# Gated delta rule with two layer norms on one core: decay matrix from broadcast row sums, masked in the exponent, output weights loaded per head

## What was changed

Row sums of g, cumulated over a chunk, are made once ahead of the slots, rounded to a coarse grid (`ghi`), written to DRAM (`g_rows`) and broadcast to all partitions, 256 KB for one item, one slot or more ahead of use. GpSimd adds a mask of 0 and -1e30 to them, and ScalarE takes the exponential unit by unit, with minus the column's sum as bias. The fine rest of the sums (`glo`) enters by two further columns of the item's scales, in `nk` and `eq`. The TensorE multiply by `gt` of each slot and GpSimd's mask of the q half go. The output weights, loaded in one piece ahead of the slots before, are loaded per head.

```diff
-NSC = 5
+NSC = 7
+SHIFT = 12288.0
+NEVER = -1e30
...
 # SyncE, ahead of the slots
-            sp.dma_start(wo[:], wout).then_inc(in_wo, 16)
+            sp.dma_start(wo[:], wout[0]).then_inc(in_wo, 16)
...
+            sp.wait_ge(pre_d, 17)
+            sp.dma_start(g_rows[0:ITEMS * U].rearrange("(c p) i -> p c i", p=P), grows).then_inc(rows_via, 16)
+            sp.dma_start(g_rows[ITEMS * U:], grows[0:(AHEAD + 1) * U, 0]).then_inc(rows_via, 16)
+            sp.wait_ge(rows_via, 32)
+
+            def log_decays(m, ring):
+
+                sp.dma_start(gr[:, ring], g_rows[bass.ts(m, U)].rearrange("u i -> (u i)").unsqueeze(0).broadcast_to([P, U * P])).then_inc(rows_in, 16)
+
+            log_decays(0, 0)
...
 # SyncE, at the start of a slot
+                wait(sp, g_gm, masked_m)
+                sp.wait_ge(rows_in, rows_m)
+                log_decays(t + AHEAD + 1, r % 2)
...
 # TensorE, ahead of the slots
-            pe.wait_ge(pre_d, 14)
-            for n, tri in enumerate((le, gt, ones)):
-                last = nc.tensor.matmul(ps[2 + n][:], tri, gall.rearrange("p a b -> p (a b)"), start=True, stop=True)
+            pe.wait_ge(pre_d, 13)
+            flat = lambda v: v.rearrange("p a b -> p (a b)")
+            nc.tensor.matmul(ps[2][:], le, flat(ghi), start=True, stop=True).then_inc(pre_p, 1)
+            for c in range(ITEMS * U // P):
+                last = nc.tensor.matmul(ps[6][:, c * P:(c + 1) * P], flat(ghi)[:, c * P:(c + 1) * P], le, start=True, stop=True)
             last.then_inc(pre_p, 1)
+            nc.tensor.matmul(ps[3][:], gt, flat(gall), start=True, stop=False)
+            nc.tensor.matmul(ps[3][:], le, flat(glo), start=False, stop=True)
+            nc.tensor.matmul(ps[4][:], ones, flat(gall), start=True, stop=True)
+            nc.tensor.matmul(ps[5][:], le, flat(glo), start=True, stop=True).then_inc(pre_p, 1)
...
 # TensorE, in a slot
-                if not steady:
-                    wait(pe, a_dec, m1)
...
-                    pe.wait_ge(a_dec, m1)
...
-                    pe.wait_ge(g_pm, m3 + 1)
...
-                pe.wait_ge(g_le, m1 + 1)
-                nc.tensor.matmul(bank(19), gt, gle[:].rearrange("p u i -> p (u i)"), start=True, stop=True).then_inc(p_d, 1)
...
+                    if r == 1:
+
+                        pe.wait_ge(in_wo, loop[0] * 16 + 32)
...
 # ScalarE, in a slot
+                if steady and r == 1:
+
+
+                    with act.If(loop[1] < 1):
+                        act.wait_ge(p_wo, m3)
+                        act.dma_start(wo[:], wout[loop[0]]).then_inc(in_wo, 16)
...
-                act.wait_ge(p_d, m1 + 1)
+                act.wait_ge(g_gm, m1 + 1)
+                act.wait_ge(d_si, m1 + 1)
                 wait(act, d_mp, 4 * m1)
-                nc.scalar.activation(dec[:], bank(19, U, P), ACT.Exp).then_inc(a_dec, 1)
+                for u in range(U):
+                    nc.scalar.activation(dec[:, u], gm[:, u], ACT.Exp, bias=si[:, r1, 0, u:u + 1]).then_inc(a_dec, 1)
...
 # VectorE, ahead of the slots
+            dve.wait_ge(pre_d, 10)
+            step(nc.vector.tensor_scalar(ghi, gall, SHIFT, None, ALU.add))
+            dve.wait_ge(pre_d, 11)
+            step(nc.vector.tensor_scalar(ghi, ghi, SHIFT, None, ALU.subtract))
+            dve.wait_ge(pre_d, 12)
+            step(nc.vector.tensor_tensor(glo, gall, ghi, ALU.subtract))
...
 # VectorE, in a slot
-                    nc.vector.tensor_scalar(eq[:], tq[:, r3, NB:2 * NB], 4 * RMS_EPS * 4 * P, None, ALU.mult).then_inc(d_eq, 1)
+                    nc.vector.scalar_tensor_tensor(by_batch(eq[:]), bc(tq[:, r3, NB:2 * NB], 2, NV), 4 * RMS_EPS * 4 * P,
+                                                   by_batch(si[:, r3, 6, :]), ALU.mult, ALU.mult).then_inc(d_eq, 1)
...
-                nc.vector.tensor_tensor(vt[:, r1].rearrange("p (b v) d -> p b (v d)", b=NB), bank(18, NB, 2 * P),
-                                        bc(nk[:], 2, 2 * P), ALU.mult).then_inc(d_vt, 1)
+                nc.vector.tensor_tensor(vt[:, r1], bank(18, U, P), bc(nk[:], 2, P), ALU.mult).then_inc(d_vt, 1)
...
-                dve.wait_ge(a_dec, m1 + 1)
+                dve.wait_ge(a_dec, 4 * (m1 + 1))
...
 # GpSimd, in a slot
-                pool.wait_ge(d_si, m1 + 1)
-                wait(pool, p_d, m1)
-                nc.gpsimd.tensor_tensor(gle[:], bc(si[:, r1, 0, :], 2, P), bc(le, 1, U), ALU.mult).then_inc(g_le, 1)
+                pool.wait_ge(rows_in, 16 * (m1 + 1))
+                wait(pool, a_dec, 4 * m1)
+                nc.gpsimd.tensor_tensor(gm[:], gr[:, (r + 1) % 2].rearrange("p (u i) -> p u i", u=U), bc(never, 1, U),
+                                        ALU.add).then_inc(g_gm, 1)
...
-                    nc.gpsimd.tensor_tensor(mp[:, rb, :, 1, :], mp[:, rb, :, 1, :], bc(le, 1, U), ALU.mult).then_inc(g_pm, 1)
...
                 pool.wait_ge(d_tq, m1 + 1)
+                nc.gpsimd.tensor_tensor(by_batch(nkr[:]), bc(tq[:, r1, 0:NB], 2, NV), by_batch(half[:]), ALU.pow).then_inc(g_nkr, 1)
+                pool.wait_ge(g_nkr, m1 + 1)
                 wait(pool, d_vt, m1)
-                nc.gpsimd.tensor_tensor(nk[:], tq[:, r1, 0:NB], half[:, 0:NB], ALU.pow).then_inc(g_nk, 1)
+                nc.gpsimd.tensor_tensor(nk[:], nkr[:], si[:, r1, 5, :], ALU.mult).then_inc(g_nk, 1)
```

More of the change, by code:

```diff
@@ L59 @@
 LN_EPS = 1e-5
-C_ID, C_LE, C_GT, C_ONE, C_OFF, C_LOW, C_END = (
-    0, P, 2 * P, 3 * P, 4 * P, 5 * P, 5 * P + BLK * BLK)
+C_ID, C_LE, C_GT, C_ONE, C_OFF, C_NEG, C_LOW, C_END = (
+    0, P, 2 * P, 3 * P, 4 * P, 5 * P, 6 * P, 6 * P + BLK * BLK)
 def build(nc, xwin, xtok, wall, wab, dtb, alog, normw, wout, fw, fscale, fbias, const, out):
@@ L76, in build @@
         wh = sb("wh", [P, WSLOT])
-        wo = sb("wo", [P, KH + 1, NV, HID])
+        wo = sb("wo", [P, NV, HID])
         cst = sb("cst", [P, C_END])
@@ L84, in build @@
         ones, off = cst[:, C_ONE:C_ONE + P], cst[:, C_OFF:C_OFF + P]
+        never = cst[:, C_NEG:C_NEG + P]
         kq = sb("kq", [P, RING, NB, 2, P])
@@ L99, in build @@
         gall = early[:, 3072:3584].rearrange("p (m u) -> p m u", u=U)
+        ghi, glo = (early[:, 512 * n:512 * (n + 1)].rearrange("p (m u) -> p m u", u=U) for n in (1, 4))
+        grows = early[:, 1024:1536].rearrange("p (c i) -> p c i", i=P)
         nega = early[:, 3584:3584 + NVH]
@@ L106, in build @@
         vch = sb("vch", [P, NB, NV, P])
-        gle = sb("gle", [P, U, P])
+        gr = sb("gr", [P, 2, U * P])
+        gm = sb("gm", [P, U, P])
         dec = sb("dec", [P, U, P])
@@ L113, in build @@
         wk = sb("wk", [P, U])
-        nk = sb("nk", [P, NB])
+        nk = sb("nk", [P, U])
+        nkr = sb("nkr", [P, U])
         half = sb("half", [P, U])
@@ L127, in build @@
             "l (a i) -> l a i", a=BLK)[:, :, 0:BLK]
+        g_rows = nc.dram_tensor("g_rows", ((ITEMS + AHEAD + 1) * U, P), F32).ap()
         from_lanes = nc.dram_tensor("from_lanes", (NBLK, 2, U, BLK, BLK), F32).ap()
@@ L133, in build @@
         og = sb("og", [P, U, P])
-        eq = sb("eq", [P, NB])
+        eq = sb("eq", [P, U])
         sso, var, rstd = sb("sso", [P, U]), sb("var", [P, U]), sb("rstd", [P, U])
@@ L146, in build @@
         in_x, in_w, in_c, in_wo = sem("in_x"), sem("in_w"), sem("in_c"), sem("in_wo")
-        in_acc, lanes_in, lanes_via, blocks_out, blocks_via, outs = (
-            sem(n) for n in "in_acc lanes_in lanes_via blocks_out blocks_via outs".split())
+        in_acc, lanes_in, lanes_via, blocks_out, blocks_via, outs, rows_via, rows_in = (
+            sem(n) for n in "in_acc lanes_in lanes_via blocks_out blocks_via outs rows_via rows_in".split())
         (p_k, p_q, p_v0, p_v1, p_z, p_ks, p_qs, p_n, p_nt, p_n2, p_v1m, p_v2m, p_v3m, p_v4m, p_y, p_py,
-         p_up, p_qkt, p_vt, p_d, p_kk, p_ot, p_wo) = (sem("pe_" + n) for n in (
-            "k q v0 v1 z ks qs n nt n2 inv1 inv2 inv3 inv4 y py up qkt vt d kk ot wo").split())
+         p_up, p_qkt, p_vt, p_kk, p_ot, p_wo) = (sem("pe_" + n) for n in (
+            "k q v0 v1 z ks qs n nt n2 inv1 inv2 inv3 inv4 y py up qkt vt kk ot wo").split())
         a_tap, a_thz, a_thkq, a_thv, a_n, a_nt, a_n2, a_o1, a_y, a_ss, a_sso, a_dec = (
@@ L160, in build @@
         d_tap = [sem(f"dve_tap_{n}") for n in ("k", "q", "v0", "v1")]
-        g_le, g_off, g_pm, g_blk, g_nk, g_rstd, g_step = (
-            sem("pool_" + n) for n in "le off p blk nk rstd step".split())
+        g_gm, g_off, g_blk, g_nkr, g_nk, g_rstd, g_step = (
+            sem("pool_" + n) for n in "gm off blk nkr nk rstd step".split())
         pre, pre_a, pre_d, pre_p = sem("pre"), sem("pre_act"), sem("pre_dve"), sem("pre_pe")
@@ L225, in _ @@
             sp.dma_start(acc[:, 0], xtok[:, NC - 1]).then_inc(in_acc, 16)
+            sp.wait_ge(pre_d, 17)
[5 more added lines that the diff above has]
+            log_decays(0, 0)
             registers = []
-            count_step = (4, 16, 1, 16 * NBLK, 16, 32, 1)
+            count_step = (4, 16, 1, 16 * NBLK, 16, 32, 1, 1, 16)
```

(54 more changed lines are left out.)

## The program it belongs to

```python
# HID 256, 16 key heads, 32 value heads, head size 128, B 2, S 1024; all float32
beta = sigmoid(b);  g = -exp(A_log) * softplus(a + dt_bias)      # one g per value head and position
def step(state, inp):                                             # scanned over the positions
    q_t, k_t, v_t, g_t, b_t = inp
    state = state * exp(g_t)
    delta = (v_t - einsum('bhkv,bhk->bhv', state, k_t)) * b_t
    state = state + k_t[..., None] * delta[..., None, :]
    return state, einsum('bhkv,bhk->bhv', state, q_t)
core_n = core * rsqrt(mean(core * core, -1) + EPS) * norm_w * silu(z)
attn = einsum('bsv,hv->bsh', core_n, Wout)
x = layernorm(x + attn);  x = layernorm(x + (x @ (weight * scale[:, None]).T + bias))
```

## Baseline

| what | us |
|---|---|
| median of 3 runs | 2748.31 |
| span of the profiled execution | 2745.0 |
| TensorE busy | 2678.9 (98%) |
| VectorE busy | 2430.3 (89%) |
| GpSimd busy | 1966.5 (72%) |
| ScalarE busy | 1263.6 (46%) |
| one slot: from one VectorE copy `si` (1400.82) to the next (1420.97) | 20.15 |
| `m_rows<-mp`, 256 KB, issue to landing | 2.2 |
| `lanes<-m_rows`, 32 KB, issue to landing | 1.9 |
| DMA traffic, mean | 30 GB/s |
| granted TensorE clock | 0.992 of full speed |

### One profiled run, no edit

How to read it: one execution, slowest core, us unless ns; L and a number is a source line. 1 busy time by engine, 2 the same in 40 slices (tenths; PEclk the granted TensorE clock), 3 DMA queues, 4 the chain that set the end, 5 groups by cost and what they waited for, 6 DMA issues and landing times.

```text
span 2745.0 us, 63884 instructions
## 1 busy us (share of the span) xinstructions
PE 2678.9 (98%) x17468; PEld 2438.2 (89%) x17468; DVE 2430.3 (89%) x5849; ACT 1263.6 (46%) x4166; POOL 1966.5 (72%) x4696
## 2 busy tenths in 40 slices
PE   4899999999999999999999999999999999999996
PEld 3799999999999999999999999999999999999995
DVE  4799899898998999989989899899998998989988
ACT  2344444444444444454444444444445444444442
POOL 0777777777777777777777777777777777777774
PEclk9899999999999999999999999999999999999998
DMA  4111010111111111111101011010110111111111
GB/s 169 20 36 20 19 36 19 33 22 30 24 20 30 25 30 23 20 30 24 31 19 36 19 24 31 19 36 19 35 21 19 36 19 30 25 30 24 20 30 37
DMA packets 301545, 81.59 MB, mean 30 GB/s; under 512 B 221464, under 2 KB 298584, under 8 KB 301144
## 3 DMA queue, kind: packets, MB, share of 16 engines
q1 hardware_dynamic: 299224, 68.68, 11.5%
q10 hardware_dynamic: 2304, 12.72, 1.4%
HBM read 36.68 MB, written 44.63 MB: 30 GB/s over the span
## 4 chain that ended last, share of the span: by engine, by line
PE 95%; DVE 2%; POOL 1%; issue 1%; DMA 1%; ACT 0%; SPq 0%; POOLq 0%; DVEq 0%
PE bank L315 38%; PE bank L321 17%; PE bank L451 8%; PE bank L327 8%; PE bank L384 8%; PE bank L426 4%; PE bank L423 4%; PE bank L443 2%; PE bank L415 2%; PE bank L409 2%; PE bank L419 2%; PE bank L294 1%; DMA nw<-normw 0%; DVE acc L791 0%; POOL prod L864 0%
## 5 line engine op out<-in xcount | busy, mean ns | idle before, releaser
L864 POOL TENSOR_TENSOR prod<-lanes,tl 32x14 f32<-32x14 f32 (+6 forms) x1820 | 549.2, 302 | 142.5
L868 POOL TENSOR_TENSOR tl<-tl,prod 32x14 f32<-32x14 f32 (+6 forms) x1820 | 490.4, 269 | 142.6 <-POOL prod L864 0.2
L321 PE MATMUL bank<-xw,wh 128*128 (+1 forms) x2096 | 509.9, 386 | 9.3 <-DVE vt L736 6.5
L836 POOL TENSOR_TENSOR gle<-si,cst 128x512 f32<-128x512 f32 x131 | 136.4, 1041 | 428.8 <-DVE si L672 428.8
L321 PEld LDWEIGHTS bank<-xw,wh 128*128 128x128 f32 x2096 | 379.3, 191 | 63.2 <-issue 9.7
L315 PEld LDWEIGHTS bank<-v,n 128*128 128x128 f32 x3072 | 402.8, 191 | 21.6
L315 PE MATMUL bank<-v,n 128*128 128x128 f32 x3072 | 404.6, 275 | 0.0
L658 DVE SCALAR_TENSOR_TENSOR ckq<-bank,wh,ckq 128x256 f32<-128x256 f32 x786 | 365.6, 479 | 12.2 <-ACT ckq L517 2.6
L658 DVE SCALAR_TENSOR_TENSOR cv<-bank,wh,cv 128x256 f32<-128x256 f32 x786 | 342.3, 477 | 4.7
L531 ACT ACTIVATE os<-bank,si 128x128 f32<-128x128 f32 x512 | 146.4, 368 | 338.2 <-PE bank L327 338.2
L522 ACT ACTIVATE n<-bank 128x512 f32<-128x512 f32 x258 | 153.0, 593 | 320.0 <-PE bank L315 320.0
(11 more groups left out here) (114 smaller groups left out, 5891.6 us busy)
## 6 DMA issues: line engine op xcount, KB each, us to landing
m_rows<-mp SPq DMA_DIRECT2D x130, 256.0 KB, 2.2
tu<-from_lanes SPq DMA_DIRECT2D x1032, 8.0 KB, 1.7
wh<-wall ACTq DMA_DIRECT2D x16, 776.0 KB, 4.3
from_lanes<-tl SPq DMA_DIRECT2D x258, 32.0 KB
wo<-wout SPq DMA_DIRECT2D x1, 4352.0 KB, 22.1
lanes<-m_rows SPq DMA_DIRECT2D x130, 32.0 KB, 1.9
xw<-xwin SPq DMA_DIRECT2D x1, 2882.0 KB, 9.3
out<-acc SPq DMA_DIRECT2D x8, 256.0 KB, 2.3
```

What stands on the lines that cost most here:

```text
L321: last = nc.tensor.matmul(bank(g, NB, WIN), w[:, n, k, :], xw[:, cx, k, :, :], start=k == 0, stop=k == KT - 1)
L864: nc.gpsimd.tensor_tensor(part, bc(lanes[:, j, j + 1:], 2, j), bc(tl[:, 0, j, 0:j], 1, n), ALU.mult).then_inc(g_step, 1)
L868: nc.gpsimd.tensor_tensor(tl[:, 0, j + 1:, 0:j], tl[:, 0, j + 1:, 0:j], part, ALU.subtract).then_inc(g_step, 1)
```

## A guess before measuring

TensorE was taken as the bound before, GpSimd or VectorE after, at 19.6 to 19.9 us a slot. A gain of 0.3 to 0.4 us in 131 slots, some 50 us, less perhaps 5 us preparation, gave 2700 us (2655 to 2738).

## On the chip

Slower: a run takes 0.53% more time than it did.

The changed kernel took 2761.25 us (median, 2758.54 to 2768.36) against 2747.74 us for the kernel before on the same chip: a ratio of 1.0053, 95% interval 1.0039 to 1.0067. It is slower by half a per cent. The profiled executions have spans of 2766.5 and 2745.0 us; that of the changed kernel is the longest of its four runs (2768.36 us).

A forecast was written before the change was run, and what follows sets the result against it.

The forecast's parts named there:

- TensorE bounds the slots, and the multiply is worth 0.86 us there: TensorE bounds every 20.15 us slot; if it stayed the bound, dropping the gt multiply gave back 113 us in 131 slots.
- GpSimd takes over as the bound, at 19.8 us for the round, 19.9 with hops: Round through mp, transfers, inversion, nk and vt: 19.8 us summed, 19.9 with hops; GpSimd or VectorE then bounds the slot.
- GpSimd waits no longer for si, so the inversion starts as soon as lanes land: On GpSimd ahead of the inversion: one mask and a wait for si of 3.3 us a slot go.
- VectorE's own round is about 19.6 us: VectorE's round per slot, with only some 0.53 us standing still for TensorE: about 19.6 us, which allows some 70 us.
- Preparation costs about 5 us: The preparation added ahead of the slots costs perhaps 5 us.
- The exponentials, the broadcast and the weights lie beside the path: ScalarE's four exponentials, the 256 KB broadcast and the loads of weights lie beside the path; no size given.
- The strongest way to the other side: Inversion shifted against VectorE's work or later lanes: round through nk 20.3 us, kernel about 2770 us; chance of slower 0.07.

## Review

### Why the prediction was wrong

The kernel was forecast at 2700 us, faster with a chance of 0.87; it is slower by 0.5%. **The main cause is a round through GpSimd: mp goes through two transfers to the inversion, GpSimd then makes nk, and VectorE needs nk for vt and then mp. The change lengthened this round from 20.03 to 20.35 us (one slot of each trace), beyond the slot that TensorE had set; the mean slot went from 20.27 to 20.40 us.** With nk made as before, and nothing else undone, the kernel took 2728.35 us in place of 2761.25: the 0.6 us more that GpSimd spends on nk (1.02 + 0.08 + 0.20 us in place of 0.69) turn a gain into a loss.

- *TensorE bounds the slots, and the multiply is worth 0.86 us there.* TensorE was busy 98% of the span, but the multiply was worth little: the kernel before without it, and with nothing else changed, took 2732.3 us, 15.1 us less than the kernel before measured beside it (2747.36 us), where 0.86 us in 131 slots would be 113 us. In the kernel before the round through GpSimd was already 20.03 us in the slot of 20.15 us: 4.90 from the end of mp to the inversion, 12.12 for the inversion, 0.66 to the end of nk at 1417.39, 0.10 for the hop, 2.25 from vt's start at 1417.61 to mp's end. The 4.90 us are not the transfers. lanes, issued at 1401.93 and 1.9 us on the way, had landed 0.8 us before the inversion started at 1404.61; GpSimd came to it only after gle, moff (its masked copy of mp's k half) and its mask of mp's q half, which all stand behind VectorE's si. Rows of that slot:

```profile
1401.15 1.04 POOL L836 TENSOR_TENSOR gle<-si,cst 128x512 f32<-128x512 f32 x1 [3.19 <-DVE si L672]
...
1401.93 0.32 SPq L259 DMA_DIRECT2D lanes<-m_rows  x1
1402.15 1.28 POOL L840 TENSOR_TENSOR moff<-mp,cst 128x512 f32<-128x512 f32 x1
...
1403.38 1.28 POOL L842 TENSOR_TENSOR mp<-mp,cst 128x512 f32<-128x512 f32 x1
...
1416.26 0.50 DVE L724 SCALAR_TENSOR_TENSOR bp<-rec,si 128x4 f32<-128x4 f32 x1
1416.70 0.69 POOL L877 TENSOR_TENSOR nk<-tq,half 128x2 f32<-128x2 f32 x1
...
1417.00 0.69 DVE L730 TENSOR_TENSOR kd<-bank,wk 128x512 f32<-128x512 f32 x1
...
1417.61 0.68 DVE L736 TENSOR_TENSOR vt<-bank,nk 128x512 f32<-128x512 f32 x1
```

By way of nk, TensorE hid the round by 0.12 us in this slot. A second way to vt left even less: VectorE's bp, a small product on the way to kd that uses nothing of the inversion, took 0.50 us here, 0.16 in most slots of the changed kernel, and ended 0.03 us after the inversion's last step (1415.89, 0.84 us long); kd and vt follow. In all 102 slots that its timelines from 300 to 2400 us show whole, bp or the small instruction tq ahead of it was held in this way. With the multiply gone, vt followed nk by 0.10 us in 52 of 103 such slots, and a bp held by the inversion in the other 51. So the round through GpSimd, by one way or the other, kept most of what TensorE set free.

- *GpSimd takes over as the bound, at 19.8 us for the round, 19.9 with hops.* This is the step that failed. The mechanism was right and the size was not; measured in a slot, the round is 20.35 us. From the end of mp to the inversion 2.2 + 1.9 us were put and 4.42 measured: 0.03 to the first issue, 0.12 more for the first transfer, and some 0.17 from landing to the inversion's start. The inversion was put at 12.1, measured 12.17; nk at 1.3, measured 1.30, but with a gap of 0.10 ahead, since tq, for which GpSimd waits, ends only behind the inversion's last step; the hop from nk to vt is 0.10; vt and mp were put at 2.25, measured 2.26. That is 0.60 us above the plain sum of the parts, of which the forecast's hops covered about 0.1: half a microsecond was missing in a sum that was to show a gain of 0.3 to 0.4 us. Held against the slot before, the change takes 0.48 us out of the round (the inversion starts 4.42 in place of 4.90 us after mp) and puts 0.74 us in between the inversion and vt (1.50 us with gaps and hop in place of 0.76). Not all of this could be read beforehand: how long the inversion waits for lanes shows only in the changed kernel, since GpSimd came later than lanes before. That VectorE's small instructions end behind the inversion's last step could.

- *GpSimd waits no longer for si, so the inversion starts as soon as lanes land.* True, though the 3.3 us a slot given for that wait held one wait of 50.1 us ahead of the slots; without it they are 2.9 us. And it opened a second loss. moff now starts when mp ends, and VectorE's si runs into it: 0.66 us in place of 0.17. si is a VectorE copy from on-chip memory that ends 0.03 us after GpSimd's instruction. The Trainium skill (SBUF — State Buffer, section "Who interferes with whom") says that a VectorE copy or tensor_scalar in a mode of two ports and a GpSimd instruction hold a shared pair of ports for a whole instruction, and the second one blocks. The trace agrees: with moff held back until after si, si took 0.17 us again. By itself that edit was worth 5 us (2756.07 us), since vt waits for nk anyway; on top of nk made as before it was worth another 31.7 us (2696.6 against 2728.35).

- *VectorE's own round is about 19.6 us.* Not shown. With moff held back until after si and nk made as before, the mean slot is 19.83 us, but no run shows VectorE's round free of GpSimd: in 100 of 105 such slots bp still ends just behind the inversion's last step, and TensorE has small waits for VectorE in what its rows count as busy. With both losses undone this layout gave 50.8 us (2747.36 to 2696.6), and not the 113 us of the multiply.

- *Preparation costs about 5 us.* Right: the first mp comes 5.0 us later.

- *The exponentials, the broadcast and the weights lie beside the path.* Nothing contradicts it: ScalarE gains 89 us of busy time and has 0% of the chain that ended last. That a longer time of the first transfer, 2.32 us from its issue to the issue of the second where it was 2.20 before, comes from the broadcast is not shown: in the slots read here the broadcast is issued 12 us earlier. What caused it stays open.

- *The strongest way to the other side.* It named the right round, 20.3 us and 2770 us, with lanes or the inversion stretched by 0.5 us. In fact no single part stretched so far; several parts of 0.03 to 0.17 us added up.

### What to carry to other kernels

When the busiest engine is relieved, look for the rounds that go through the other engines and close from slot to slot, and add each up over a slot of the kernel before, from start to start, so that hops and issue times are in it. If the sum falls short of the slot by 0.1 us, expect about that much from the relief and no more, unless it shortens the round as well; here 0.86 us of TensorE time was worth 0.12 us. Look also for small instructions that take longer than elsewhere and end together with another engine's: no list of waits shows such a hold. An idle GpSimd is no sign of slack when it idles for a transfer inside such a round, and two tiny instructions on it in place of one (1.30 us in place of 0.69) can cost more than a large product elsewhere saves.

### What the runs showed of the hardware

- GpSimd's power of 128 x 4 numbers takes 1.02 us and of 128 x 2 numbers 0.69 us, where a product of 128 x 4 takes 0.20 us.
- VectorE's si of 128 x 28 numbers takes 0.17 us alone and 0.66 us when it starts 0.94 us into a moff of 1.57 us. moff itself takes 1.57 us there and 1.27 us when it comes after si.
- Beside the inversion's last step (a GpSimd product of 32 x 256 numbers, 0.84 us), VectorE's bp, a product of 128 x 4 numbers from two tiles, took 0.48 to 0.82 us in place of 0.16 and ended 0.02 to 0.03 us after that step in the slots shown. In the kernel before, VectorE's reciprocal of 128 x 4 numbers from one tile took 0.18 us where it ran beside the same step.
- TensorE's records can be busy without a gap while a product waits: the same eight records took 0.89 us in the kernel before and 1.08 us in the changed kernel with moff held back until after si and nk made as before, where they came upon VectorE's v.
